# Adding the top-2 experts' answers inside the next layer's fill, with their loads on two queues

### What does this kernel compute?

```python
# second layer: top-2 mixture of 8 experts, F = 512
x1 = layernorm(x)
gate, index = top_k(softmax(x1 @ router_w), 2)
out = (x1 @ wv * sv) * gelu(x1 @ w * s)        # by the expert picked
out = out @ w1 * s1
x = x + sum(gate * out, over the two picks)
# third layer: attention by random features, 16 heads
x = x + relu(attention(layernorm(x)) @ Wo.T @ Wfc.T + b)
```

### Which lines change?

The answers' buffer, gates and load semaphores move to a class `Answers` that lives across both layers. The top-2 layer ends after the last scatter has landed. The 16 loads are issued at the start of the feature attention, the first answers by SyncE (ahead of the switch experts' weights), the second by ScalarE. VectorE adds both answers, each with a fused multiply-add by its gate: sequences 0 to 2 each before its statistics, 3 to 5 right behind them and before `out_b` is taken, 6 and 7 in rounds 1 and 2.

```diff
...
+class Answers:
+
+
+    def __init__(self, chip, ctx, name, top, slots, rows=None):
+        self.top, self.y_rows = top, chip.nc.dram_tensor(f"{name}_y_rows", (slots, D), F32, kind="Internal").ap()
+        self.rows = chip.sb(ctx, f"{name}_answers", [P, top, NT, D]) if rows is None else rows
+        self.gates = chip.sb(ctx, f"{name}_answer_gates", [P, top, NT])
+        self.loaded = [chip.nc.alloc_semaphore(name=f"{name}_answers_loaded{q}") for q in range(B)]
+
+    def load(self, eng, k):
+        for q in range(B):
+            at = 1 + k * NT * P + q * S
+            eng.dma_start(self.rows[:, k, q * TPS:(q + 1) * TPS, :], self.y_rows[at:at + S, :].rearrange("(t p) d -> p t d", p=P)).then_inc(self.loaded[q], 16)
+
+    def add(self, chip, dve, chain, q):
+        dve.wait_ge(self.loaded[q], 16 * self.top)
+        for k in range(self.top):
+            for n in range(q * TPS, (q + 1) * TPS):
+                ins = dve.scalar_tensor_tensor(chip.x[:, n, :], self.rows[:, k, n, :], self.gates[:, k, n:n + 1], chip.x[:, n, :], ALU.mult, ALU.add)
+            chain.link(ins)
+
+
...
@@ -890,11 +910,6 @@
                     sp.dma_start(wo[b % NW][:], w_out[bass.ds(e, 1)].rearrange("e k f -> (e k) f")).then_inc(weights_out[b % NW], 16)
                 for u in range(NY):
                     sp.wait_ge(sent[u], len(range(u, NB, NY)) * (16 * Q))
-                for i in range(B):
-                    for k in range(top):
-                        at = 1 + k * NT * P + i * S
-                        sp.dma_start(answers[:, k, i * TPS:(i + 1) * TPS, :],
-                                     y_rows[at:at + S, :].rearrange("(t p) d -> p t d", p=P)).then_inc(answered[i], 16)
 
             @block.gpsimd
             def _(pool):
@@ -935,13 +950,6 @@
                             kw = {"scale": col} if glu else {"bias": col}
                             ins = act.activation(g[b % 2][:, j, :], cols(h_bank[jj], j), act_fn, **kw)
                         ins.then_inc(g_ready, 1)
-                if top > 1:
-                    for i in range(B):
-                        act.wait_ge(answered[i], 16 * top)
-                        for t in range(TPS):
-                            n = i * TPS + t
-                            ins = act.mul(answers[:, 1, n, :], answers[:, 1, n, :], pick_gates[:, 1, n:n + 1])
-                        ins.then_inc(scaled, 1)
 
             @block.vector
             def _(dve):
@@ -973,18 +981,6 @@
                     if b:
                         take_answer(b - 1)
                 take_answer(NB - 1)
-                order = Chain(dve, add_order)
-                for i in range(B):
-                    dve.wait_ge(answered[i], 16 * top)
-                    for t in range(TPS):
-                        n = i * TPS + t
-                        ins = dve.scalar_tensor_tensor(chip.x[:, n, :], answers[:, 0, n, :], pick_gates[:, 0, n:n + 1],
-                                                       chip.x[:, n, :], ALU.mult, ALU.add)
-                    if top > 1:
-                        order.link(ins)
-                        dve.wait_ge(scaled, i + 1)
-                        xs_ = chip.x[:, i * TPS:(i + 1) * TPS, :]
-                        dve.tensor_tensor(xs_, xs_, answers[:, 1, i * TPS:(i + 1) * TPS, :], ALU.add)
 
             @block.tensor
             def _(pe):
...
@@ -2177,6 +2172,7 @@
         with nc.Block() as block:
             @block.sync
             def _(sp):
+                answers.load(sp, 0)
                 experts.load(sp)
 
             @block.vector
@@ -2248,12 +2244,14 @@
                     c.link(dve.scalar_tensor_tensor(tiles(q), y[:], 0.0, tiles(q), ALU.max, ALU.add))
 
                 dve.memset(minus_half[:], -0.5).then_inc(minus_half_ready, 1)
-                statistics(0)
                 for u in range(2):
                     ins = dve.memset(v[u][:, :, :, DC:], 1.0)
                 ins.then_inc(ones_ready, 1)
-                for q in range(1, AHEAD):
+                for q in range(AHEAD):
+                    answers.add(chip, dve, c, q)
                     statistics(q)
+                for q in range(AHEAD, 6):
+                    answers.add(chip, dve, c, q)
                 bk.wait_filled(dve, ("out_b",), 0)
                 bk.drain(dve.tensor_tensor(out_b[:], ps(("out_b",))[:, 0:D], held.bfc, ALU.add), ("out_b",))
                 bk.wait_read(dve, ("out_b",), 0)
@@ -2268,6 +2266,8 @@
                         add(i - 2)
                     if i < B:
                         shift(i)
+                    if i in (1, 2):
+                        answers.add(chip, dve, c, 5 + i)
                     if i + AHEAD < B:
                         statistics(i + AHEAD)
                     if 1 <= i <= B:
@@ -2318,6 +2318,8 @@
 
             @block.scalar
             def _(act):
+                answers.load(act, 1)
+
                 def take_turned(job, out):
                     bk.wait_filled(act, job, 0)
                     bk.drain(act.copy(out, ps(job)[:]), job)
@@ -3125,8 +3127,11 @@
             if layer is cosine_attention:
                 layer(chip, part(prefix), held, part("L2_attn_"), features, part("L1_attn_"))
             elif layer is feature_attention:
-                layer(chip, features, experts)
+                layer(chip, features, experts, top2_answers)
                 earlier.close()
+            elif layer is top2_glu_experts:
+                top2_answers = Answers(chip, earlier, "l0f", 2, 1 + 2 * NT * P + blocks_of(2, GB) * GB)
+                layer(chip, part(prefix), top2_answers)
             elif layer is switch_experts:
                 layer(chip, part(prefix), experts)
                 between.close()
```

More of the change, by code:

```diff
@@ L593, in bcast, with route @@
     return ap2.rearrange("p (m o) -> p m o", o=1).to_broadcast([ap2.shape[0], m, n_after])
-def route(chip, ctx, L, NR, bias, top=None, capacity=None, load_behind=None):
+def route(chip, ctx, L, NR, bias, top=None, pick_gates=None, capacity=None, load_behind=None):
     nc = chip.nc
@@ L604, in route @@
     picks = [chip.sb(ctx, f"{L}_pick{k}", [P, NT, E8]) for k in range(top or 0)]
-    pick_gates = chip.sb(ctx, f"{L}_pick_gates", [P, top, NT]) if top else None
+    if top and pick_gates is None:
+        pick_gates = chip.sb(ctx, f"{L}_pick_gates", [P, top, NT])
     if capacity:
@@ L847, in place, with block_experts @@
     return expert, source, target
-def block_experts(chip, L, top, xn_rows, y_rows, expert, source, target, pick_gates, w_in, w_out, act_fn, glu):
+def block_experts(chip, L, top, xn_rows, y_rows, expert, source, target, w_in, w_out, act_fn, glu):
     nc = chip.nc
@@ L865, in block_experts @@
         g = each(2, "g", [P, J, GB]) if glu else h
-        answers = sb("answers", [P, top, NT, D])
         warm = sb("warm", [P, 1])
@@ L870, in block_experts @@
         fetched, sent = [sem(f"fetched{u}") for u in range(NX)], [sem(f"sent{u}") for u in range(NY)]
-        answered = [sem(f"answered{i}") for i in range(B)]
         xT_turned, xT_ready, h_summed, g_ready, v_summed, h_ready, y_summed, y_ready = (
             sem(n) for n in ("xT_turned", "xT_ready", "h_summed", "g_ready", "v_summed", "h_ready", "y_summed", "y_ready"))
-        scaled, add_order = sem("answers_scaled"), sem("add_order")
         hidden_ready = h_ready if glu else g_ready
@@ L1030, in _, with top2_glu_experts @@
                 answer(NB - 1)
-def top2_glu_experts(chip, w):
+def top2_glu_experts(chip, w, answers):
     L = "l0f"
@@ L1036, in top2_glu_experts @@
         xn_rows = chip.nc.dram_tensor(f"{L}_xn_rows", (1 + NT * P, D), F32, kind="Internal").ap()
-        y_rows = chip.nc.dram_tensor(f"{L}_y_rows", (1 + 2 * NT * P + blocks_of(2, GB) * GB, D), F32, kind="Internal").ap()
         with ExitStack() as first:
             normalise_and_route(chip, first, L, w["router_w"], turned_out=False, rows_out=xn_rows)
-        _, picks, pick_gates = route(chip, ctx, L, E8, None, top=2)
+        picks = route(chip, ctx, L, E8, None, top=2, pick_gates=answers.gates)[1]
         expert, source, target = place(chip, ctx, L, 2, picks, GB)
-        block_experts(chip, L, 2, xn_rows, y_rows, expert, source, target, pick_gates, w["in"], w["out"], ACT.Gelu_apprx_tanh, True)
+        block_experts(chip, L, 2, xn_rows, answers.y_rows, expert, source, target, w["in"], w["out"], ACT.Gelu_apprx_tanh, True)
 class SwitchWeights:
@@ L2116, in prepare, with feature_attention @@
         pool.tensor_scalar(self.scaled_bias[:, 1:2], self.bk, float(DH1) ** -0.25, 0.0, ALU.mult, ALU.add).then_inc(self.prepared, 1)
-def feature_attention(chip, held, experts):
+def feature_attention(chip, held, experts, answers):
     nc = chip.nc
```

### Where does the old version spend its time?

The page is one execution under the profiler, slowest core; times in us unless marked ns, Lnnn a source line. Parts: engine busy times, 40 slices in busy tenths (PEclk is TensorE's granted clock), DMA queues, the critical chain, the costliest instruction groups (busy, mean ns, idle before and its releaser), DMA issues. The chain is left out here.

```text
span 3192.8 us, 44372 instructions
## 1 busy us (share of the span) xinstructions
PE 2820.4 (88%) x14293; PEld 1767.3 (55%) x14320; DVE 1636.5 (51%) x4050; ACT 1511.9 (47%) x3080; POOL 1585.0 (50%) x1609
## 2 busy tenths in 40 slices
PE   6796889696757898875997999999999999999999
PEld 4565778484753343334993444444444444677777
DVE  4436333565246999985333555555555555311112
ACT  3430222331447777741224566666665555343333
POOL 0012565331637998973443555555555555599200
PEclk9898999797878999997998999999999999999999
DMA  5002555300112222216000000000000000000000
GB/s 170 0 27 75 159 168 158 117 1 27 42 52 67 80 74 77 74 55 209 24 21 1 1 0 0 0 0 0 0 0 0 0 0 1 21 14 8 14 7 27
DMA packets 90998, 141.34 MB, mean 44 GB/s; under 512 B 12315, under 2 KB 48038, under 8 KB 90838
## 3 DMA queue, kind: packets, MB, share of 16 engines
q1 hardware_dynamic: 80726, 118.93, 12.4%
q0 software_dynamic: 9728, 19.94, 2.4%
q10 hardware_dynamic: 384, 0.46, 0.1%
HBM read 122.71 MB, written 24.97 MB: 46 GB/s over the span
## 5 line engine op out<-in xcount | busy, mean ns | idle before, releaser
L1791 POOL TENSOR_TENSOR l3a_p<-l3a_p,l3a_rden 128x512 f32<-128x512 f32 x512 | 522.0, 1041 | 481.9 <-DVE l3a_rden L1827 479.2
L1817 DVE CUSTOM_DVE_ANT_0 l3a_p<-bank,relative_bias 128x512 f32<-128x512 f32 x512 | 333.4, 689 | 213.8 <-PE bank L1966 207.0
L1887 ACT ACTIVATE l3a_p<-l3a_p,l3a_low 128x512 f32<-128x512 f32 x512 | 365.3, 718 | 4.5 <-DVE l3a_low L1817 4.5
L1975 PEld LDWEIGHTS bank<-ident,l3a_p 128*128 128x128 f32 x2048 | 228.4, 140 | 162.7 <-issue 158.1
L2708 POOL TENSOR_TENSOR l2a_dBu<-l2a_du,l2a_bs 128x1024 f32<-128x1024 f32 x128 | 299.3, 2352 | 34.4 <-DVE l2a_h L2932 33.0
L1893 ACT COPY l3a_pT<-bank 128x512 f32<-128x512 f32 x256 | 150.3, 587 | 323.8 <-PE bank L1975 323.4
L2932 DVE TENSOR_TENSOR_SCAN l2a_h<-bank,l2a_dBu 128x1024 f32<-128x1024 f32 x128 | 290.4, 2280 | 8.7 <-ACT bank L2839 8.7
L1966 PE MATMUL bank<-l3a_kT,l3a_qT 64*128 64x512 f32 x1024 | 291.3, 645 | 1.0 <-ACT l3a_kT L1878 0.7
L1560 ACT ACTIVATE l3f_h<-bank,l3f_b 128x512 f32<-128x512 f32 x256 | 175.3, 688 | 244.9 <-PE bank L1668 241.5
L1975 PE MATMUL bank<-ident,l3a_p 128*128 128x128 f32 x2048 | 273.6, 276 | 0.6 <-ACT l3a_pT L1893 0.5
L1677 PEld LDWEIGHTS bank<-l3f_w,l3f_h 128*128 128x128 f32 x2048 | 237.6, 192 | 27.3 <-issue 27.3
(11 more groups left out here) (516 smaller groups left out, 4954.9 us busy)
## 6 DMA issues: line engine op xcount, KB each, us to landing
l2a_bs<-l2a_b_rows SPq DMA_DIRECT2D x128, 256.0 KB, 3.3
l0fe_wi<-in_L_ffn_in_dram SPq DMA_DIRECT2D x40, 516.0 KB
l0fe_wo<-in_L_ffn_out_dram SPq DMA_DIRECT2D x40, 320.0 KB
by_place<-by_distance SPq DMA_DIRECT2D x16, 512.0 KB, 14.4
relative_bias<-by_place SPq DMA_DIRECT2D x16, 448.0 KB
l0fe_answers<-l0f_y_rows SPq DMA_DIRECT2D x16, 256.0 KB, 5.1
l3f_w<-in_L_ffn_W_dram SPq DMA_DIRECT2D x16, 256.0 KB, 3.1
switch_out<-in_L_ffn_out_dram SPq DMA_DIRECT2D x1, 2560.0 KB, 14.1
```

Source lines behind the costliest of these rows:

```text
L1791: ins = pool.tensor_tensor(a, a, rden[:, t, h:h + 1].to_broadcast([P, S]), ALU.mult)
L1817: bk.drain(dve.tensor_tensor_reduce(p[u % 2][h][:, t, :], ps(job)[:], bias[:, u % HP * 2 + h, b0:b0 + S], 1.0, 3.0e38, ALU.add, ALU.min, l ...
L1887: ins = act.activation(a, a, ACT.Exp, bias=low[h][:, t:t + 1], scale=-1.0, accum_out=den[:, t, h:h + 1])
L1975: ins = pe.transpose(ps(job)[:, t * P:(t + 1) * P], p[u % 2][h][:, t, kt * P:(kt + 1) * P], chip.ident[:])
```

### How long did it take before?

| | us |
|---|---|
| median of three (lowest, highest) | 3200.86 (3197.53, 3204.15) |
| profiled execution, its own time | 3194.53 |
| its span in the profile | 3192.8 |
| TensorE busy in the span | 2820.4 (88%) |
| VectorE busy in the span | 1636.5 (51%) |
| mean granted TensorE clock | 0.947 |

### Faster or slower?

Change in run time: +0.26%.

The changed kernel is slower: 3203.67 us against 3197.78 us before (medians of 34 runs each; their quotient is 1.0018). The ratio on record is 1.0026 with a 95% interval of 1.0015 to 1.0036. A second set of 10 runs gave 1.0032 (1.0008 to 1.0057). The forecast was 3194.5 us, a gain of 6.4 us; what came was a loss of 5.9. The loss is small beside the spread of single runs (3193.6 to 3218.7). The kernel before, timed again against itself, gave 1.0016 (1.0000 to 1.0031), and beside those ten runs the median of the changed kernel's ten is only 1.0022 times as long. So only the long set carries the size, and that not exactly.

What follows compares the result with a forecast made beforehand. The prediction put the old layer's tail of reloading and adding answers on the path. Removing it gains 20.4 us, less 10.2 (fill), 2.3 (rounds) and 1.5 (TensorE's clock): a gain of 6.4 us, to 3194.5 us, range 3188.5 to 3200.

Steps and rivals of the forecast that it cites:

- 20.4 us of border removed: Border between the layers: with reload and additions gone from the old layer's end, the new layer begins 20.4 us earlier.
- a longer fill: Feature attention's start: VectorE's wait, six additions and three statistics precede the first reduction; 10.2 us of the gain goes back.
- two rounds of the attention: Rounds 1 and 2: additions ahead of a step with 0 and 1.89 us slack cost about 2.0 and 0.3 us.
- a colder TensorE: Fill: TensorE, idle some 5 us before the value matmuls, may run them at the lower clock, costing 1.5 us.
- The begin of the new layer: Border after the last scatter's landing at 568.7: the layer begins about 1.1 us later, near 569.9.
- The tail of 20 us: Old layer's end: only reload and addition of the answers run after the last scatter's landing, and they are on the path.
- The wait for the first loads: Start of the fill: VectorE waits some 3.3 us for the first pair of loads.
- The additions and statistics of the fill: Fill, on VectorE: six additions take 14.2 us and three statistics 4.1 us before bank 7 is freed.
- the loads don't pace VectorE: Fill: loads don't set the pace; in the old order eight additions behind their pairs took 2.1 us apiece.
- The way to a slower kernel that the prediction named: Fill: queues and switch weights contend, pairs land 4 us or more apart, VectorE waits for each; about 3208 us.

### Why was the prediction wrong?

The forecast was a gain of 6.4 us: 20.4 us of border removed, 10.2 of them given back in a longer fill, 2.3 in two rounds of the attention, 1.5 to a colder TensorE. Measured was a loss of 5.9 us (ratio 1.0026, 1.0015 to 1.0036), to which the forecast had given a chance of 0.06. The terms, in us, with two pairs of traces, each of a changed kernel and a kernel before:

| term | forecast | first pair | second pair |
|---|---|---|---|
| new layer begins sooner | 20.4 | 16.2 | 15.1 |
| given back from its begin to its first reduction | 10.2 + 1.5 | 15.4 | 17.1 |
| given back in rounds 1 and 2 | 2.3 | 7.6 | 8.6 |
| sum | 6.4 sooner | 6.8 later | 10.6 later |

**Main cause.** VectorE is on the path in the new layer's fill (the stretch up to the first reduction of round 0) and in rounds 1 and 2, so the additions were moved from one place on the path to another, and what their loads and they cost there, with TensorE's lower clock in the rounds, is more than the earlier begin brought. From the last block's output to the first reduction the kernel before took 40.7 and 37.7 us (two traces), the changed one 39.8 and 39.7: nothing is gained. Rounds 1 and 2 then took 38.5 and 39.4 us in place of 30.9 and 30.8. With the additions of these rounds moved into the fill the rounds took 29.2 us, and with the arithmetic of the additions left out altogether the kernel fell by 0.5% against the changed one, to 0.9976 of before (0.9955 to 0.9996).

**The begin of the new layer was mis-sized, by 4.2 us.** The prediction let it begin 1.1 us after the last scatter had landed. It began 6.6 us after the last scatter's issue, since GpSimd's drain (its last instruction ahead of the barrier that ends the block) took 8.39 us, 5.6 of them behind the last scatter's issue, while SyncE was ready 4.1 us earlier. In eight traces of both kernels and the variants the layer began 1.0 to 1.1 us after the last drain of the block had ended, whichever engine's that was. The drain was in the kernel before too, hidden behind the reload. The tail of 20 us hid something, and only the rest of it could be won.

**The wait for the first loads was taken as 3.3 us and was 5.05.** In the old order the first pair took 3.6 us from its first issue. With both queues issuing at once eight loads took 8.44 and 8.99 us, 1.1 us each. The cause of the slower start is open: issued by the same two queues ahead of the barrier, the first pair landed 4.0 us after its first issue. Issuing them there doesn't help: the first addition then came with the layer's begin, but the begin itself moved from 10.6 to 14.4 us, and the kernel stayed at 1.0029 of before. "DMA: Bandwidth & Descriptors" of the Trainium skill, section "Issuing engines are not separate DMA queues", says that two issuing engines save only the time to initiate. The traces agree: from the first issue to the last landing the 16 loads took 18.6 and 18.7 us with two queues and 18.2 and 17.2 us with one.

**The additions and statistics of the fill were taken as 18.3 us and took 20.0.** None of the six additions but the first waits for a load, so the loads don't pace VectorE, as forecast: the pairs landed 1.8 to 2.4 us apart. The way to a slower kernel that the prediction named, pairs 4 us apart that put the time at 3208 us, didn't happen, and that this time lies near the measured one is luck. The last three additions took 8.40 us, not 7.1: two of their 24 instructions took 1.01 us each in place of 0.34, both beside a GpSimd instruction.

**The clock in the fill was rightly named.** VectorE takes `out_b` when its work in the fill is done, and only this frees the PSUM bank for the value matmuls. From taking `out_b` to the first reduction it took 4.2 us; the prediction had 2.4, and 1.5 more for a lower clock. Five idle matmuls put into TensorE's gap ahead of it brought 1.8 us of it back.

Together 4.2 + 1.8 + 1.7 + 1.8 us (the last from the end of VectorE's work to the first reduction, 4.2 us in place of 2.4) are 9.5 us, 1.5 of which had been priced as a colder TensorE. Of the 10.2 us that were to be kept at the first reduction, 0.8 was left in the first pair of traces; in the second pair the changed kernel was 2.0 us behind.

**The rounds were the largest miss: 2.3 us forecast, about 8 measured.** Two steps failed. One was to price an addition at its 2.36 us in isolation and to set the old slack against it. In round 1 the step behind the addition (`keep_own`, which feeds TensorE's next matmuls) moved by 3.9 us, in round 2 by 2.0: from the end of the shift, VectorE's step ahead of the addition, it now took 5.9 and 5.3 us, before 2.0 and 3.3. The addition itself took 3.94 and 3.29 us beside GpSimd's work (3.95 and 4.72 in the second trace). TensorE waited 2.4 us for that step, 5.4 in the second trace, never before. The other was to put TensorE's clock in the rounds at nothing: the only term for it, 1.5 us, was for the fill. The granted clock was 0.82 and 0.87 in place of 1.00 and 0.90, and TensorE was busy 4.3 us more for nearly the same count of matmuls, 2.3 in the second pair. That is the larger part of the loss in the first pair and the smaller in the second. How much of the lower clock the additions bring isn't settled: in four traces with additions in the rounds it was 0.82 to 0.90, in four without 0.89 to 1.00. It isn't the long idle time of the fill: with TensorE kept busy there it was 0.85 and 0.89 all the same.

"SBUF — State Buffer" of the Trainium skill, section "Who interferes with whom", says that a VectorE instruction with two SBUF inputs contends with a GpSimd instruction that reads SBUF, and that the ports they share are an exclusive lock. The traces agree. Of the 16 addition instructions in rounds 1 and 2 twelve took 0.34 to 0.35 us. The other four took 0.55 to 1.19 us: each began while GpSimd ran one of its instructions on 128x512 or 128x1024 elements, or 3 ns before that one began, and ended 0.14 us after that instruction had ended. In the five traces with additions 29 instructions did so, the earliest begun 0.02 us before GpSimd's. With both additions moved to a part of the fill in which GpSimd ran nothing, all 16 took 0.34 to 0.35 us. It isn't every GpSimd instruction: beside those on 128x128 elements or fewer the additions took 0.34 to 0.42 us.

**What stays open.** From the last block's output to the end of the feature attention the changed kernel takes 9 to 15 us longer in the traces, the whole kernel is 5.9 us slower in the medians. With the additions taken out of the two rounds these were 9 to 10 us shorter, the fill was 4.3 us longer, and yet the kernel's ratio, 1.0022, wasn't apart from the changed kernel's; so the sizes of the terms are shown in the traces, not in the time of the whole kernel. Behind the last round's first reductions the changed kernel took 32.9 us at a granted clock of 0.74 in one trace and 26.0 us in the other, the kernel before 26.0 and 26.1 us, and whether that is the change or chance is open. In the same traces the loop over the expert blocks ahead of it, in which no instruction was changed, took 248.0 and 250.1 us from first to last output, against 255.7 and 260.9 before. Whether the moved buffers do that or chance is open too. Nor is a single profile a median: the second profiled execution of the changed kernel took 3189.4 us, where the median of its ten runs was 3205.8.

### What carries over to other kernels?

Work is hidden only under an engine that waits: here the additions went to VectorE, which paced the fill as soon as it had them (19.8 us busy of 29.4), and into rounds in which TensorE waited for it next. Before a tail is priced as removable, list what else runs in it unseen, here a drain of 8.4 us on GpSimd. An operation's time in isolation is not its price beside another engine: look at the single instructions, not at their mean. Then measure the most that can be won first: with the additions left out altogether the gain was 0.24% (0.04 to 0.45).

### What did the runs show of the hardware?

- GpSimd's drain at the end of a block with indirect DMAs took 8.38 to 8.39 us in each of the eight traces, 5.6 us of it behind the last DMA's issue. The drains of the other engines there took 0.01 to 2.2 us.
- An addition with two SBUF inputs (128x128, f32) took 0.34 to 0.35 us alone. Started while GpSimd ran an instruction on 128x512 or 128x1024 elements (or up to 0.02 us before), 29 instructions in five traces ended 0.14 to 0.15 us after that one's end and took up to 1.21 us; beside GpSimd instructions on 128x128 elements or fewer it took 0.34 to 0.42 us.
- Loads of 256 KB issued at the same time from two queues took 1.06 and 1.12 us each to issue in the layer's fill, and 0.94 and 0.99 us ahead of the barrier; one queue alone took 0.86. From the first issue to the last landing the 16 loads took 18.6 and 18.7 us from two queues (both traces of the changed kernel), 18.2 and 17.2 us from one (both of the kernel before).
- TensorE's granted clock in rounds 1 and 2 wasn't raised by five idle matmuls in the 7 us ahead of round 0 (0.85 and 0.89), though the matmuls just behind them ran at full speed.
